# Attention of one transformer layer: steps grouped in twos, and sums of weights closed every eight steps instead of every sixteen

## What was changed

The list is made in batches of two steps: the eight score matmuls of both, then the products of the two steps of the batch before. Closings and the denominators' entries stand at fixed numbers of batches behind. A chunk holds eight steps instead of sixteen. The denominators' copy waits for the closings of its own tile.

```diff
-CHUNK = 16
+CHUNK = 8
 def attention_plan(NT):
-    plan, late, evacuated, now = [], [], [], 0
-    for g in range(NG):
-        for i in range(NT):
-            for j in range(TB * (i + 1)):
-                plan.append(("s", g, i, j))
-                late.append((g, i, j))
-                if len(late) > 2:
-                    products(plan, evacuated, now, *late.pop(0))
-                plan.append(("t", g, i, j))
...
-                if len(late) > 1:
-                    plan.append(("a", *late[0]))
...
+    steps = [(g, i, j) for g in range(NG) for i in range(NT) for j in range(TB * (i + 1))]
+    plan, due = [], {}
+
+    def later(batch, *entry):
+        due.setdefault(batch, []).append(entry)
+
+    for batch in range(len(steps) // 2 + 8):
+        now, before = steps[2 * batch:2 * batch + 2], steps[2 * batch - 2:2 * batch] if batch else []
+        for g, i, j in now:
+            plan += [("s", g, i, j), ("t", g, i, j)]
...
+        for g, i, j in before:
+            plan.append(("p", g, i, j))
+            if j == TB * (i + 1) - 1:
+                plan.append(("n", g, i, 0))
+        for g, i, j in now:
             plan.append(("a", g, i, j))
-        products(plan, evacuated, now, g, i, j)
-    return plan + [e for _, e in sorted(evacuated)]
+            if ends_chunk(i, j):
+                later(batch + 2, "d", g, i, j // CHUNK)
+            if j == TB * (i + 1) - 1:
+                later(batch + 2, "e", g, i, 0)
+                later(batch + 4, "c", g, i, 0)
+                later(batch + 7, "r", g, i, 0)
+        plan += due.pop(batch, [])
+    return plan
...
-def products(plan, evacuated, now, g, i, j):
-
-    if j > 1 and ends_chunk(i, j - 2):
-        plan.append(("d", g, i, (j - 2) // CHUNK))
-    plan.append(("p", g, i, j))
-    if j == TB * (i + 1) - 1:
-        plan.append(("n", g, i, 0))
-
-        evacuated += [(now + 1, ("d", g, i, j // CHUNK)), (now + 2, ("e", g, i, 0))]
-        evacuated += [(now + 4, ("c", g, i, 0)), (now + 9, ("r", g, i, 0))]
...
-                    dve.wait_ge(chunk_done, chunk)
+                    dve.wait_ge(chunk_done, chunks_upto[m])
```

More of the change, by code:

```diff
@@ L456, in _ @@
             step(NL - 1, 1, last=True)
-CHUNK = 16
+CHUNK = 8
 def attention_plan(NT):
-    plan, late, evacuated, now = [], [], [], 0
-    for g in range(NG):
-        for i in range(NT):
-            for j in range(TB * (i + 1)):
-                plan.append(("s", g, i, j))
-                late.append((g, i, j))
-                if len(late) > 2:
-                    products(plan, evacuated, now, *late.pop(0))
-                plan.append(("t", g, i, j))
[L477 to L485, removed]
-                if len(late) > 1:
-                    plan.append(("a", *late[0]))
-    for n, (g, i, j) in enumerate(late):
-        if n:
-            plan.append(("a", g, i, j))
-        products(plan, evacuated, now, g, i, j)
-    return plan + [e for _, e in sorted(evacuated)]
@@ new lines, in attention_plan @@
+    steps = [(g, i, j) for g in range(NG) for i in range(NT) for j in range(TB * (i + 1))]
[6 more added lines that the diff above has]
+            plan += [("s", g, i, j), ("t", g, i, j)]
+            nxt = g * NT + i + 2
+            if j == 0 and nxt % NT > 1 and nxt < NG * NT:
+                plan.append(("l", nxt // NT, nxt % NT, 0))
+            if i + 1 == NT and g + 1 < NG and j in (TB + 3, 2 * TB + 3):
+                plan.append(("l", g + 1, j // (2 * TB), 0))
+        for g, i, j in before:
[3 more added lines that the diff above has]
+        for g, i, j in now:
+            plan.append(("a", g, i, j))
+            if ends_chunk(i, j):
[5 more added lines that the diff above has]
+        plan += due.pop(batch, [])
@@ L548, in attention @@
             adds_upto[g, i, j] = adds_in_plan
+    chunks_upto = [g * sum(-(-TB * (n + 1) // CHUNK) for n in range(NT)) + sum(
+        -(-TB * (n + 1) // CHUNK) for n in range(i + 1)) for g in range(NG) for i in range(NT)]
     def adds_for(g, i, j):
```

## The computation

```python
q, k, v = (proj(Wq), proj(Wk), proj(Wv))
scores = jnp.einsum('bhqd,bhkd->bhqk', q, k) * scale
causal = jnp.tril(jnp.ones((T, T), dtype=bool))
w = jnp.where(causal, jax.nn.relu(scores - ATTN_THRESHOLD), 0.0)
w = w / (jnp.sum(w, axis=-1, keepdims=True) + EPS)
out = jnp.einsum('bhqk,bhkd->bhqd', w, v)
```

## Baseline

| what | value |
|---|---|
| time, median of 3 (lowest, highest) | 2517.22 us (2514.95, 2519.66) |
| the profiled execution's own time, its span | 2517.55 us, 2515.9 us |
| busy: TensorE, its weight loads | 2260.2 us (90%), 1146.9 us (46%) |
| busy: VectorE, ScalarE, GpSimd | 1612.5 us (64%), 1342.6 us (53%), 388.9 us (15%) |
| 700 to 1000 us, inside attention: TensorE, VectorE, ScalarE busy | 286.07, 276.48, 251.52 us of 300 |

### Profiler output for the unedited kernel

How to read it: one execution, slowest core, us unless ns; L and a number is a source line. 1 busy time by engine, 2 the same in 40 slices (tenths; PEclk the granted TensorE clock), 3 DMA queues, 4 the chain that set the end, 5 groups by cost and what they waited for, 6 DMA issues and landing times. The chain is left out here.

```text
span 2515.9 us, 33772 instructions
## 1 busy us (share of the span) xinstructions
PE 2260.2 (90%) x12573; PEld 1146.9 (46%) x12573; DVE 1612.5 (64%) x1817; ACT 1342.6 (53%) x1720; POOL 388.9 (15%) x306
## 2 busy tenths in 40 slices
PE   5999969999999999999999999959869999999990
PEld 3788843333333333333333333324447555555550
DVE  3443318999989999898998989937876122221222
ACT  2333328888888888888888888803321222222220
POOL 0000001200112001110012110133300122222220
PEclk7999979999999999999999999979979999999995
DMA  5444367400563005630056300077730999999977
GB/s 197 169 168 184 147 182 145 85 6 16 108 127 81 10 11 112 127 81 10 5 113 132 81 10 6 1 222 232 227 132 23 342 331 338 332 341 339 331 252 276
DMA packets 226688, 379.34 MB, mean 151 GB/s; under 512 B 25008, under 2 KB 107984, under 8 KB 226576
## 3 DMA queue, kind: packets, MB, share of 16 engines
q1 hardware_dynamic: 205264, 316.91, 42.2%
q0 software_dynamic: 17088, 52.54, 7.3%
q10 hardware_dynamic: 4224, 8.39, 0.9%
HBM read 292.01 MB, written 85.74 MB: 150 GB/s over the span
## 5 line engine op out<-in xcount | busy, mean ns | idle before, releaser
L651 ACT ACTIVATE at_w<-s_ps 128x1024 f32<-128x1024 f32 (+3 forms) x1152 | 1043.0, 954 | 235.1 <-PE s_ps L727 227.8
L685 DVE TENSOR_TENSOR at_acc<-at_acc,at_w 128x2048 f32<-128x2048 f32 (+1 forms) x480 | 1022.0, 2129 | 62.6 <-POOL at_w L708 16.1
L727 PE MATMUL s_ps<-at_q_stack,at_k_stack 128*128 128x512 f32 (+3 forms) x2304 | 663.7, 408 | 22.1 <-DMA at_vals<-v_scratch 22.1
L742 PE MATMUL num_ps<-at_w,at_vals 128*32 128x512 f32 (+3 forms) x4608 | 576.3, 572 | 59.8 <-POOL at_w L708 39.7
L727 PEld LDWEIGHTS s_ps<-at_q_stack,at_k_stack 128*128 128x128 f32 x2304 | 378.4, 189 | 533.0 <-ACT at_w L651 415.0
L708 POOL TENSOR_SCALAR_AFFINE_SELECT at_w<-at_w 128x512 f32<-128x512 f32 x128 | 183.9, 1449 | 1230.9 <-ACT at_w L651 1230.4
L742 PEld LDWEIGHTS num_ps<-at_w,at_vals 128*32 128x32 f32 x4608 | 95.2, 108 | 260.7 <-issue 175.3
L1386 POOL DMA_INDIRECT acc_scratch<-e_y,e_to_rows x64 | 92.1, 1438 | 372.9 <-DMA acc_scratch<-e_y,e_to_rows 139.8
L685 DVE TENSOR_TENSOR at_acc<-at_w 128x2048 f32<-128x2048 f32 (+1 forms) x48 | 105.6, 2199 | 48.3 <-ACT at_w L651 48.3
L291 DVE SCALAR_TENSOR_TENSOR f_parts<-proj_ps,f_parts 128x512 fp32r<-128x512 f32 x64 | 44.2, 691 | 132.0 <-ACT f_parts L235 131.8
L1059 PE MATMUL d_y_ps<-d_woT,d_oT 128*128 128x512 f32 x256 | 115.2, 605 | 10.5 <-POOL d_oT L885 10.5
(11 more groups left out here) (193 smaller groups left out, 2196.6 us busy)
## 6 DMA issues: line engine op xcount, KB each, us to landing
at_k_stack<-k_scratch SPq DMA_DIRECT2D x128, 256.0 KB, 5.1
at_q_stack<-q_scratch SPq DMA_DIRECT2D x128, 256.0 KB, 8.1
first_wg<-in_L_ffn_w_gate_dram SPq DMA_DIRECT2D x16, 1536.0 KB, 7.6
first_wu<-in_L_ffn_w_up_dram SPq DMA_DIRECT2D x16, 1536.0 KB, 11.4
first_wd<-in_L_ffn_w_down_dram SPq DMA_DIRECT2D x16, 1536.0 KB, 11.1
e_wg<-in_L_ffn_w_gate_dram SPq DMA_DIRECT2D x16, 1536.0 KB, 7.6
e_wu<-in_L_ffn_w_up_dram SPq DMA_DIRECT2D x16, 1536.0 KB, 11.4
e_wd<-in_L_ffn_w_down_dram SPq DMA_DIRECT2D x16, 1536.0 KB, 12.3
```

The source lines that it names most:

```text
L651: nc.scalar.activation(w[:, step % 4, 2 * half:2 * half + 2, q0:], s_ps[:, pair_banks(step, half), q0:], ACT.Relu, bias=SHIFT).then_inc(re ...
L685: nc.vector.tensor_tensor(total, prev, w[:, step % 4, :, q0:], ALU.add).then_inc(added, 1)
L727: last = nc.tensor.matmul(s_ps[:, banks.start + n, q0:], kst[:, h, j * P:(j + 1) * P], qst[:, i % 4, h, q0:], start=True, stop=True)
L742: last = nc.tensor.matmul(num[h * HD:(h + 1) * HD, q0:], vals[:, j, h * HD:(h + 1) * HD], w[:, step % 4, h, q0:], start=(j == 0), stop=last_j)
```

## A guess before measuring

TensorE was taken to set the pace in attention. Slower batches +13 us, closings +16 and product waits going away -32 summed to -3 us on 2517: 2514 us, no change; range 2474 to 2556 us.

## Timing with the edit

New time over old: 1.0128, so slower.

The changed kernel takes 2551.58 us (three runs, 2549.34 to 2554.37) against 2517.22 us: ratio 1.0128, interval 1.0112 to 1.0144. It is slower by 34.4 us. In the profiled executions the attention, from its first score matmul to its last product, grew from 1274.4 to 1305.9 us, +31.5.

The account below looks back on a forecast made before the run.

Parts of the forecast that it names:

- Its own way to slower: Attention: masks still queue behind VectorE's adds, no wait goes, a batch takes 4.35 us: 25 + 16 gives 2558 us; slower 0.40.
- The saved changes between scores and products: TensorE in attention: batches of two halve the changes, so two steps would lose about 0.35 us of their 4.24.
- I take 4.30: Full batch in attention: a chain through first relu, last score pair and products gives 4.24 us, taken as 4.30.
- the term of 13 us: Attention's 224 full batches: waiting for the ring of three bank pairs eats the saving and adds 13 us.
- The closings: Closing sums on TensorE: 80 in place of 48, all beside products, cost 68 us instead of 52, +16.
- The waits of the products: TensorE's products idled 59.8 us, mostly for causal masks and the numerators' copy; 32 us of this would go.
- VectorE off the path: VectorE in attention: with 32 adds fewer, it stays off the path that sets the time.

## Afterwards

### Why the prediction was wrong, term by term

The forecast was no change, 2514 us: +13 us for a slower pace of the batches (two steps each), +16 for 32 more closings (the products with ones that end a chunk of the running sum, now of eight steps and not sixteen), -32 for waits of the products that would go. The measured change is +34.4 us, from 2517.2 to 2551.6: in the profiled executions attention grew by 31.5, and the rest lies in later stages, whose time varies by a few us between executions. The forecast's range, 2474 to 2556 us, held the measured time, but not for its reasons. Its own way to slower, 2558 us, which lay outside that range, came near by luck: it had the waits stay, and they went, and it had batches of 4.35 us, and they took 4.45.

**The main cause of the slower time: a full batch of two steps takes 4.45 us, where two steps took 4.24.** A batch is the score matmuls of two steps and then the products of the two steps before; a full one holds no diagonal block. It writes its scores to four pairs of PSUM banks and there are three in turn, a ring, so its last score pair waits for the batch's own first relu, and the products stand behind that pair. In the changed kernel TensorE idled 96.1 us ahead of scores, ended by relus, about once in each of the 288 batches. A needless relu of 0.42 us placed in front of that first relu lengthened every full batch to 4.75 us and the kernel to 2636 us, though ScalarE idled 0.7 us in each batch; placed in that idle time it left full batches at 4.45 us and the kernel at 2560 us, near the changed kernel's 2552. In the 168 batches away from a tile's edges (its first two and last two batches), batches with the chunk of sixteen kept cost 34 us more by this than the old order.

**The saved changes between scores and products: right, and worth nothing by themselves.** The forecast had two steps losing 0.35 us of changes, in which TensorE goes over from one shape of matmul to the other, if nothing else stood in the way. The 16 product matmuls of a batch do start their successor after 1.86 us, not 2 x 1.00. The Trainium skill, "TensorEngine Tiling (Array Packing)", section "Key Properties", says that changing the tiling mode drains the engine; the trace agrees, with some 0.15 us behind the products for one change. But TensorE spends what it saved in the waiting told above.

**"I take 4.30": the step that failed.** The forecast put a full batch at 4.30 us. It saw the chain, and named it as what eats the saving, but priced two of its links from rows where they are shorter. For first scores to relu, relu, last pair and products it took 0.76 + 0.97 + 0.66 + 1.85 = 4.24, and 0.06 for what it had not counted. The trace has 0.85 + 1.08 + 0.66 + 1.86 = 4.45.

- First scores to relu, 0.85 and not 0.76 us. The 0.76 came, in the kernel before, from the second relu of a step, which waits for its scores alone. The first relu of a step waits for scores, old products and old adds, and the chain runs through that one. With the two old waits put into an instruction ahead of it, it started 0.77 us behind the scores, batches fell to 4.37 us and the kernel to 2528 us. The Trainium skill, "Perfetto Trace Analysis", section "Identifying Dependency Chains", says that an instruction that waits on several engines may have extra wait instructions put before it; the trace agrees: such an instruction stands ahead of each relu with three waits. Ahead of a batch's first relu it starts 0.77 us behind the scores, and the relu 0.08 us behind it.
- The relu, 1.03 us, and 0.05 us from its end to the start of the last pair, not 0.97. The 0.97 was half of a row of two relus, and neighbours overlap: four take 3.77 us, where four times 1.03 would be 4.12. This chain pays the whole length of one. The Trainium skill, "ScalarE: Activation LUTs", section "What ACT_TABLE_LOAD costs", gives an overlap of about 93 ns for back-to-back instructions; here it is (4.12 - 3.77) / 3 = 0.12 us, and the measurement decides.

So the term of 13 us was too small: over the 224 full batches for which the forecast counted it, 0.21 us each are 47 us. In the 168 of them away from a tile's edges 34 us were measured; the other 56, the first two of each tile, hold waits of their own.

**The closings: right in price.** Thirty-two more at 0.85 us are 27 us, of which the forecast took off 11 for better places, which left 16. With the chunk of sixteen put back alone, the changed kernel gave 27.5 us of attention back and took 2521.9 us, 0.12% more than the kernel before. What the forecast didn't have is that the same chunk in the old order costs only 5 us (2525.0 us): there it also takes away 15 us of TensorE's waiting at the edges of tiles; the waits for masks alone fell by 12 (39.7 to 27.6 us). The batches had taken that waiting away already, so the two halves of the change, +2 and +5 us alone, cost 34 together.

**The waits of the products: gone, with about the gain counted on.** The forecast counted on 32 of 59.8 us; 58.7 went. With the chunk of sixteen kept, batches changed attention by +4.0 us. Against the 47 us of the slower pace that is a gain of 43 us elsewhere, where 32 for the waits and 11 for the closings' places were counted on; how it divides between the two no run shows. So the error of the sum is nearly all in the 4.30. The first two batches of a tile didn't get shorter: 266.3 us after, 266.5 before. The numerators' copy no longer holds the products; it now runs in front of the second batch's first relu, which starts 1.56 us behind its scores in place of 0.85. Adding up what was measured: 34.0 us for the slower pace away from the edges, 27.5 for the closings, and 30.1 less at the edges of the tiles make 31.4 us, the growth of attention.

**VectorE off the path: right.** Even with the chunk of sixteen and its 32 adds put back, full batches stayed at 4.45 us.

### What to carry to other kernels

Before grouping work to save changes between kinds, count the buffers of the ring in between: a group larger than the ring, as four pairs on three here, waits for its own first consumer, and its length can then be the sum of a chain, not of one engine's work. Price each link of a chain from a row in which that very instruction, with all its waits, was waited for; a half of an overlapped pair or a sibling with fewer waits is too short. And two changes that remove the same idle time are paid for it only once, while their costs add: alone they cost 2 and 5 us here, together 34.

### What the runs showed of the hardware that wasn't expected

A ScalarE instruction with three waits started 0.85 us behind the first of the score matmuls that it waited for, one with a single wait 0.76; in the kernel before the same two values stand for the two halves of a step, and idle time before it made no difference (a single-wait relu after 1.1 us of idling still started at 0.77). Moving two waits that had long been met into an instruction ahead took some 23 us off a kernel of 2552.

A causal mask by GpSimd, 128x512, took 0.63 us where VectorE stood idle beside it, and 1.48 us in the mean of the 123 in the kernel before that ran beside VectorE's work.
